# Retention's last three steps laid into the first expert block, and half of the first-layer expert weights split during the projections

## The chip, the cores and the metric

The kernel runs on one core of a Trainium2 chip. The metric is the device time of one execution in microseconds (us), here the median of several runs. The engines are TensorE (PE; its weight loads are listed apart as PEld), VectorE (DVE), ScalarE (ACT), GpSimd (POOL) and the queue that issues most transfers (SP).

## The reference, cut to what matters

The input is 16 sequences of 256 tokens with 128 channels. Layer 0 is causal attention and a top-2 mixture of experts. Layer 1, cut here to what the change touches, is a retention block and a dense mixture of eight experts with gates:

```python
# retention, 8 heads of 16 channels
scores = jnp.einsum('bnhd,bmhd->bhnm', q, k) * D[None]      # D: decay, causal
ret = jnp.einsum('bhnm,bmhd->bnhd', scores, v)
ret = (ret - mu) * jax.lax.rsqrt(var + EPS)                 # per head
out = (gated * sigmoid(gated) + ret * gn_w + gn_b) @ W2     # gated = x @ W1
# experts, all eight for every token
probs = softmax(x @ Wr + br)                                # kept up to 0.8 of the sum
h = relu(einsum('bth,ehf->betf', x, W1) + b1)               # F = 512
y = einsum('betf,efh->beth', h, W2) + b2
x = x + retention + einsum('bte,beth->bth', gate, y)
```

## The kernel before

Each engine runs its own program, written out in the order in which its instructions are issued; the engines meet only in semaphores (`wait_ge` and `then_inc`). An instruction that waits holds up all that stands behind it on its engine. Layer 1 has three stages.

**Projections**, 16 steps b, one for each sequence: TensorE turns the normalised x, ACT copies its high part, DVE its low part into `x_hl`, TensorE multiplies with the high and low parts of the weights, ACT takes the SiLU of the gate and normalises three sequences ahead (`parts`, `step1`). The middle steps are a loop; steps 0 to 3 and 12 to 15 are written out. POOL has no work here.

**Retention**, steps s = 0 to 20 in `run_steps` (B + 1 + TAIL1 = 21). Sequence s passes through it as through a pipeline. TensorE in step s: the scores of s (`scores1`), the weighting of s - 1 (`weigh1`), the turn of z of s - 3 (`turn_z`), the turn of the heads of s - 1 (`turn1`), the projection of s - 4 (`project1`). DVE: the masks of s (line 1334), the heads of s - 2 (`normalise_heads`, z in line 1313), the addition to x of s - 4 (`add_retention`, line 1320), the square sums of s - 1 (line 1326). ACT: copies of scores, the copy of o, the deviations, `put_heads`, `put_turned`. POOL: two operations on z (lines 690 and 692) in step b, which follow DVE's z of its step s = b + 1. Beside these run the gates: DVE compares the probabilities (s = 3 to 8), POOL multiplies the result into `order` in eight parts (b = 8 to 15, line 713), DVE sums them in five parts (`sum_before`, s = 12 to 16), `keep_experts` follows at s = 16; TensorE turns the gates at s = 17, into a half of a memory bank whose other half `add_retention` reads; ACT copies them to `gT`; SP writes them to memory and reads them back as rows spread over all partitions, `gate_b`, one transfer for each expert.

Also beside these, the first-layer expert weights `w1` are prepared, one of eight experts in every two steps: SP loads `w_raw` and `w1_first`, POOL subtracts the one from the other (`centre`, line 674), ACT copies the high part (line 960), POOL subtracts that to get the low part (line 697). `w_raw` has two buffers, so the load of expert e waits for the low part of expert e - 2. The second-layer weights `w2` go through the same two buffers: DVE casts the high part (`split_weights`, line 1379), POOL subtracts (`low_w2`, line 704).

Steps 16 to 20 make no new scores. TensorE fills them with the first four `hidden` products of the experts.

**Experts**, eight blocks j of 512 tokens, each with 32 units m (8 experts by 4 chunks). `hidden(j, m)` is a group of three matmuls (line 1638), ACT and DVE split its result into a high part `f_h` (line 892) and a low part `f_l` (line 1385), `output(j, m)` is again three matmuls (line 1859), of which the third needs `f_l`. TensorE runs `hidden` three units ahead. After four units DVE weighs the expert's result with its row of gates:

```python
dve.wait_ge(y_mm, j * UNITS + e * FC + FC)
dve.wait_ge(gate_in[e], j * 16 + 16)
```

The first block is written out, so that w2 can be prepared in it. Its first `output` waits for the low part of w2 of expert 0.

Of the kernel before, what the change touches and what calls it, by code (L numbers as in the profile page):

```python
# [10 lines left out]
ALU = mybir.AluOpType  # L11
# [49 lines left out]
def build(nc, a, out):  # L61
    ctx = ExitStack()
    with ctx:
# [224 lines left out]

        def run_steps(step):

            for s in range(B + 1 + TAIL1):
                step(s)

        def pair_added(b):
# [82 lines left out]
        ps_zt = ps[:, 7, S:2 * S]  # L377
        EARLY, LATE = slice(0, NT * 3 // 4), slice(NT * 3 // 4, NT)
        TAIL0 = 4
        TAIL1 = 4  # L380
        SUMS = 5
        PARTS = 8


        def ps_t(u): return ps[:, 4 * u, 0:S]
# [17 lines left out]
        def _(sp):  # L403
# [119 lines left out]
            for u in range(2):  # L523
                sp.wait_ge(w1_lo, E - 1 + u)
                load_raw("w2_e", u, u)


            sp.wait_ge(gt_put, 1)
# [10 lines left out]
                sp.wait_ge(x2_done, j + 1)  # L539
                sp.dma_start(out[ds(j * BLK, BLK)].rearrange("(t p) d -> p t d", p=P), x[:, ds(j * TPB, TPB), :]).then_inc(out_done, 16)  # L540
            for e in range(E):
                if e in (2, 4):
                    for n in (e, e + 1):
                        sp.wait_ge(w2_lo, n - 1)
                        load_raw("w2_e", n, n % 2)
                load_gate(0, e)
# [17 lines left out]
        def _(pool):  # L564
# [93 lines left out]
            run_groups(slot, tail=TAIL0)  # L658


            def values(b):

                for k in range(2):
                    last = nc.gpsimd.tensor_copy(v1_ring[:, b % 2, :, :, :].rearrange("p t (h k) d -> p t h k d", k=2)[:, :, :, k, k * HD1:(k + 1) * HD1],
                                                 v1[:, b * TB:(b + 1) * TB, 0:D].rearrange("p t (h k d) -> p t h k d", k=2, d=HD1)[:, :, :, k, :])
                last.then_inc(v1_here, 1)
            pool.wait_ge(lg1_put, B + CREDIT)
            pool.wait_ge(sg_put, B)

            def centre(e, v):  # L670

                pool.wait_ge(raw_in[v], e // 2 * 16 + 16 if isinstance(e, int) else (e - v) * 8 + 16)
                pool.wait_ge(first_in, e * 16 + 16)
                nc.gpsimd.tensor_tensor(w_raw[:, v, :], w_raw[:, v, :], w1_first[:, :], ALU.subtract).then_inc(centred, 1)

            nc.gpsimd.memset(v1_ring[:, :, :, :, :], 0.0).then_inc(padded, 1)
            pool.wait_ge(padded, 1)
            for b in range(2):
                values(b)
            centre(0, 0)  # L680

            def step(b):
                e = b // 2
                if 1 <= b and b + 1 < B:
                    pool.wait_ge(pv1_done, 2 * b)
                    values(b + 1)
                if b >= 1:
                    pool.wait_ge(z_a, b)
                    tiles = z[:, (b - 1) % 2, :, :]
                    nc.gpsimd.tensor_tensor(tiles, tiles, gn_w[:, :].unsqueeze(1).broadcast_to([P, TB, D]), ALU.mult).then_inc(z_b, 1)  # L690
                    pool.wait_ge(z_b, b)
                    nc.gpsimd.tensor_tensor(tiles, tiles, sg[:, (b - 1) * TB:b * TB, :], ALU.add).then_inc(z_done, 1)
                if b % 2 == 1 and b + 1 < B:
                    centre(e + 1, (e + 1) % 2)
                if b % 2 == 0 and b < B:
                    pool.wait_ge(w1_hi, e + 1)
                    nc.gpsimd.tensor_tensor(r32(w1_l[:, e, :]), w_raw[:, e % 2, :], w1_h[:, e, :], ALU.subtract).then_inc(w1_lo, 1)
            def put_ones(some, parts):
                for i in parts:
                    nc.gpsimd.memset(x_hl[0:1, i, some], 1.0 - i).then_inc(ones_put, 1)  # L700
# [3 lines left out]
                nc.gpsimd.tensor_tensor(r32(w2_l[:, e, :]), w_raw[:, e % 2, :], w2_h[:, e, :], ALU.subtract).then_inc(w2_lo, 1)  # L704

            for b in range(B + 1):
                step(b)
                if b == 3:
                    put_ones(slice(0, BLK), (0, 1))
                if 8 <= b < 8 + PARTS:  # L710
                    pool.wait_ge(gates_done, b - 7)
                    tiles = slice((b - 8) * (NT // PARTS), (b - 7) * (NT // PARTS))
                    nc.gpsimd.tensor_tensor(order[:, tiles, :, :], order[:, tiles, :, :],
                                            p1[:, tiles, :].unsqueeze(2).broadcast_to([P, NT // PARTS, E, E]), ALU.mult).then_inc(gates_done, 1)
                if b >= B - 1:
                    low_w2(b - (B - 1))


            def add_expert(j, e):
# [19 lines left out]
        def _(act):  # L739
# [126 lines left out]
            def parts(b, v):  # L866
# [7 lines left out]
                if more(b, 3):  # L874
                    act.wait_ge(tr_done, B + b + 2)
                    normalise(b + 3, 1 - u)

            def step1(b, v):
                parts(b, v)
                if isinstance(b, int) and b == 3:  # L880

                    act.wait_ge(std_ready, B + 2)
                    nc.scalar.activation(warm[:, :], std[:, 0:1], ACT.Silu)
# [50 lines left out]
            def step(s):  # L934
                if s < B:
                    act.wait_ge(s1_done, s + 1)
                    for i in (2 * s, 2 * s + 1):
                        if i >= 3:
                            act.wait_ge(pv1_done, i - 2)
                        nc.scalar.activation(sc[:, i % 3, :, 2 * P:3 * P].rearrange("p (c x) t -> p c x t", x=2), rectangle(i % 2), ACT.Copy).then_inc(copied, 1)  # L940
                if s + 1 < B:
                    halve(s + 1)
                if 0 <= s - 1 < B:
                    evacuate1(s - 1)
                if 0 <= s - 2 < B:
                    deviation_of(s - 2)
                if s == B + 1:
                    act.wait_ge(gt_mm, 1)
                    nc.scalar.activation(gT[:, :], ps_o1, ACT.Copy).then_inc(gt_put, 1)
                if 0 <= s - 1 < B:  # L950
                    put_heads(s - 1)
                if 0 <= s - 3 < B:
                    put_turned(s - 3)
                if s == 1:
                    act.wait_ge(pick_d, 2)
                    nc.scalar.activation(p1_x[:, 1, :, :], p1_x[:, 0, :, :], ACT.Exp).then_inc(pick_e, 1)
                if s % 2 == 1 and s < B:
                    e = s // 2
                    act.wait_ge(centred, e + 1)
                    nc.scalar.activation(r32(w1_h[:, e, :]), w_raw[:, e % 2, :], ACT.Copy).then_inc(w1_hi, 1)  # L960
                if 0 <= s - B - 2 < AHEAD:
                    hidden_unit(0, s - B - 2)
            run_steps(step)

            def body(j):
                for m in range(AHEAD if known_block(j) == 0 else 0, UNITS):
                    hidden_unit(j, m)
            run_blocks(act, body)

# [2 lines left out]
        def _(dve):  # L972
# [355 lines left out]
            def heads_step(s):  # L1328
# [15 lines left out]
                if 3 <= s < 9:  # L1344
                    for j in ((0, 1), (2,), (3,), (4,), (5, 6), (7,))[s - 3]:
                        compare(j)
                if 0 <= s - (B - 4) < SUMS:
                    sum_before(s - (B - 4))
                if 0 <= s - 1 < B:
                    square_sums(s - 1)  # L1350
                if s == B:
                    keep_experts()
                if s == B + 1:
                    dve.wait_ge(pv1_done, 2 * B)
                    split_weights(0)
                if s == B + 3:
                    split_unit(0, 0)
                    split_weights(1)
                if s == B + 4:
                    split_unit(0, 1)  # L1360


# [62 lines left out]

            def finish(j):
                dve.wait_ge(acc_turned, j + 1)
                tiles = x[:, ds(j * TPB, TPB), :]
                nc.vector.tensor_tensor(tiles, tiles, ps[:, 6, :].rearrange("p (t c) -> p t c", t=TPB), ALU.add).then_inc(x2_done, 1)
            dve.wait_ge(x_attn, 2 * B)  # L1430

            def body(j):
                for m in range(2 if known_block(j) == 0 else 0, UNITS):
                    split_unit(j, m)
                    if known_block(j) == 0 and m % FC == 3 and m // FC + 2 < E:
                        split_weights(m // FC + 2)
                    if m % FC == 2:
                        if m >= 6:
                            gate_expert(j, (m - 6) // FC)
                        elif known_block(j) != 0:  # L1440
                            gate_expert(j - 1, E - 1)
                    if m == 8 and known_block(j) != 0:
                        finish(j - 1)
# [10 lines left out]
        def _(pe):  # L1454
# [366 lines left out]
            def step(s):  # L1821
                if s < B:
                    scores1(s)
                if s == B:
                    pe.wait_ge(masked, 2 * B)
                    pe.wait_ge(copied, 2 * B)
                if 0 <= s - B <= AHEAD:
                    hidden(0, s - B)
                if 0 <= s - 1 < B:
                    weigh1(s - 1, 0)  # L1830
                    weigh1(s - 1, 1)
                if 0 <= s - 3 < B:
                    turn_z(s - 3)
                if 0 <= s - 1 < B:
# [35 lines left out]
            def body(j):  # L1870
                for m in range(UNITS):

                    if (known_block(j) != 0 or m > 0) and (known_block(j) != NB - 1 or m + AHEAD < UNITS):
                        hidden(j, m + AHEAD)
                    output(j, m)
                    if m == 4 and known_block(j) != 0:
                        turn_sum(j - 1)
# [74 lines left out]
```

## Time and profile before

| quantity | us |
|---|---|
| median of 3 runs | 826.07 |
| lowest and highest run | 824.61, 826.63 |
| the profiled execution | 826.96 |
| its span in the trace | 825.2 |
| projections | 338 to 371 |
| retention, steps 0 to 15 | 371 to 451 |
| its last steps | 451 to 469 |
| first expert block | 469 to 516 |
| the other seven | 516 to 825 |

The span is the time between the first and the last record of the trace; what the execution took beyond it lies before and after. All times in the rows are microseconds from the span's start. The borders of the stages are rounded.

### The profile page before, as it was taken

To read this page: it belongs to the slowest core of one execution; us is meant where nothing else is said; L and a number is where in the kernel's file an instruction comes from. 1 tells how busy PE (TensorE), PEld (TensorE's weight loads), DVE (VectorE), ACT (ScalarE), POOL (GpSimd) and SP (SyncE) were. 2 spreads that over 40 slices of the span, in tenths; PEclk is the share of its full clock that TensorE was granted. 3 is DMA by queue.
4 is the path that set the end of the run, shared out by engine and by line. 5 is a ranking of instruction groups with operands and counts; after the bars stand their busy time and mean duration, and the time that the engine had idled before them with its cause. 6 is when DMAs were issued, how large, how long until landed. Compare 5 with 4: busy or idle time off the path is not lost.

```text
span 825.2 us, 17724 instructions
## 1 busy us (share of the span) xinstructions
PE 746.4 (90%) x6148; PEld 584.2 (71%) x6148; DVE 556.5 (67%) x1076; ACT 421.2 (51%) x788; POOL 312.0 (38%) x399
## 2 busy tenths in 40 slices
PE   4767888998999999787889699999999999999997
PEld 3644555676876666685666488888888888888886
DVE  4956789864566787575988576666666666666565
ACT  4724345555456666775766244444444444444442
POOL 1752247552064867003768445121212121212211
PEclk9987789999999999896999799999999999999999
DMA  5773446343025552000211272211112111212100
GB/s 182 213 227 107 135 141 235 109 118 92 8 95 148 172 167 57 17 1 27 65 51 45 72 164 53 64 52 45 56 51 64 44 57 51 64 38 64 51 14 13
DMA packets 58130, 70.71 MB, mean 86 GB/s; under 512 B 6608, under 2 KB 37840, under 8 KB 58064
## 3 DMA queue, kind: packets, MB, share of 16 engines
q1 hardware_dynamic: 56320, 67.46, 27.3%
q0 software_dynamic: 1024, 2.10, 0.8%
q8 instruction: 41, 0.67, 0.3%
q10 hardware_dynamic: 720, 0.27, 0.1%
q14 instruction: 25, 0.20, 0.1%
HBM read 53.80 MB, written 15.86 MB: 84 GB/s over the span
## 4 chain that ended last, share of the span: by engine, by line
PE 76%; DVE 9%; issue 4%; DMA 4%; ACT 3%; POOL 2%; SPq 2%; ACTq 0%; DVEq 0%
PE ps L1638 24%; PE ps L1859 21%; PE ps L1566 3%; PE ps L1747 3%; PE ps L1549 3%; PE ps L1514 2%; PE ps L1497 2%; DMA q_st<-m_neg 2%; PE ps L1546 2%; PE ps L1702 2%; DVE m L1164 1%; PE ps L1667 1%; PE ps L1768 1%; PE ps L1572 1%; PE ps L1510 1%
## 5 line engine op out<-in xcount | busy, mean ns | idle before, releaser
L892 ACT ACTIVATE f_h<-ps 128x512 fp32r<-128x512 f32 x256 | 152.9, 598 | 197.4 <-PE ps L1638 197.4
L1385 DVE SCALAR_TENSOR_TENSOR f_l<-ps,f_h 128x512 fp32r<-128x512 f32 x256 | 176.1, 691 | 114.5 <-ACT f_h L892 113.3
L1638 PE MATMUL ps<-x_hl,w_h 128*128 (+1 forms) x512 | 201.3, 393 | 0.0
L724 POOL TENSOR_TENSOR acc<-acc,yt 128x512 f32<-128x512 f32 x55 | 70.9, 1289 | 249.9 <-DVE yt L1423 249.9
L808 ACT ACTIVATE probs<-ps 128x1536 f32<-128x1536 f32 x64 | 92.9, 1451 | 68.7 <-PE ps L1549 68.7
L1638 PEld LDWEIGHTS ps<-x_hl,w_h 128*128 128x128 f32 x512 | 96.8, 189 | 19.8
L1859 PE MATMUL ps<-f_l,w_h 128*128 128x512 f32 x256 | 99.9, 390 | 0.3 <-DVE f_l L1385 0.3
L1638 PE MATMUL ps<-x_hl,w_l 128*128 (+1 forms) x256 | 100.1, 391 | 0.0
L1859 PE MATMUL ps<-f_h,w_h 128*128 128x512 f32 x256 | 100.0, 391 | 0.0
L1859 PE MATMUL ps<-f_h,w_l 128*128 128x512 f32 x256 | 99.8, 390 | 0.0
L633 POOL TENSOR_SCALAR_AFFINE_SELECT probs<-probs 128x512 f32<-128x512 f32 x96 | 64.4, 694 | 90.2 <-ACT probs L808 89.8
L1164 DVE TENSOR_REDUCE m<-ps 128x4 f32<-128x1024 f32 x64 | 77.7, 1215 | 4.9 <-PE ps L1514 4.7
L1859 PEld LDWEIGHTS ps<-f_l,w_h 128*128 128x128 f32 x256 | 48.1, 188 | 11.0 <-DVE f_l L1385 1.0
L1859 PEld LDWEIGHTS ps<-f_h,w_h 128*128 128x128 f32 x256 | 48.2, 188 | 10.0
L1859 PEld LDWEIGHTS ps<-f_h,w_l 128*128 128x128 f32 x256 | 48.2, 188 | 9.9
L1638 PEld LDWEIGHTS ps<-x_hl,w_l 128*128 128x128 f32 x256 | 48.4, 189 | 9.5
L1251 DVE RECIPROCAL rden<-ps 128x8 f32<-128x8 f32 x64 | 13.2, 206 | 55.7 <-PE ps L1667 55.6
L1159 DVE TENSOR_REDUCE m<-ps 128x4 f32<-128x512 f32 x64 | 43.6, 681 | 5.8 <-PE ps L1501 5.8
L1334 DVE TENSOR_TENSOR sc<-ps,upto 128x1024 f32<-128x1024 f32 x32 | 37.7, 1217 | 9.0 <-PE ps L1747 8.8
L1566 PE MATMUL ps<-probs,v_ring 128*16 128x256 f32 x512 | 41.7, 399 | 2.2 <-DVE wv_tok L1253 2.2
L1423 DVE SCALAR_TENSOR_TENSOR yt<-ps,b,gate_b 128x512 f32<-128x512 f32 x56 | 41.6, 743 | 1.4 <-PE ps L1859 1.4
L1514 PE MATMUL ps<-k_st,q_st 72*128 72x256 bf16 x256 | 42.1, 290 | 0.0
(226 smaller groups left out, 1400.6 us busy)
## 6 DMA issues: line engine op xcount, KB each, us to landing
gate_b<-gate_rows SPq DMA_DIRECT2D x64, 256.0 KB, 3.2
k_st<-qk_parts SPq DMA_DIRECT2D x32, 288.0 KB
q_st<-qk_parts SPq DMA_DIRECT2D x96, 96.0 KB
qk_parts<-qk_p SPq DMA_DIRECT2D x16, 384.0 KB, 2.8
y_tok<-zero SPq DMA_DIRECT2D x8, 512.0 KB, 3.6
w_raw<-in_w_e SPq DMA_DIRECT2D x16, 256.0 KB, 2.8
x_rows<-xn_ring SPq DMA_DIRECT2D x16, 128.0 KB, 2.6
w_up<-in_w_up SPq DMA_DIRECT2D x8, 256.0 KB, 2.8
```

Source lines behind the costliest of these rows:

```text
L633: nc.gpsimd.affine_select(tiles, tiles, pattern=[[0, GH], [1, P]], compare_op=ALU.is_ge, fill=0.0, base=0, channel_multiplier=-1)\
L724: nc.gpsimd.tensor_tensor(acc[:, :], acc[:, :], yt[:, e % 2, :], ALU.add).then_inc(summed, 1)
L808: nc.scalar.activation(probs[:, at(g, 2), :, :], ps[:, 3:6, :], ACT.Exp, scale=float(D) ** -0.5)\
L892: nc.scalar.activation(r32(f_h[:, m % 4, :]), ps[:, m % 4, :], ACT.Relu).then_inc(f_hi, 1)
L1159: nc.vector.tensor_reduce(m8[:, at(g, 2), :, 0], ps[:, first, :].rearrange("p (h k) -> p h k", h=GH), AX.X, ALU.max).then_inc(early_max, 1)
L1164: nc.vector.tensor_reduce(m8[:, at(g, 2), :, 1], ps[:, first + 1:first + 3, :].rearrange("p c (h k) -> p (c h) k", h=2), AX.X, ALU.max).th ...
L1385: nc.vector.scalar_tensor_tensor(out=r32(f_l[:, m % 4, :]), in0=ps[:, m % 4, :], scalar=0.0, in1=f_h[:, m % 4, :], op0=ALU.max, op1=ALU.su ...
L1423: nc.vector.scalar_tensor_tensor(out=acc[:, :] if e == 0 else yt[:, e % 2, :], in0=ps[:, 4 + e % 2, :], scalar=b2[:, e:e + 1], in1=gate_b[ ...
L1514: last = nc.tensor.matmul(dst(1 + h // 2)[:, h % 2 * S:(h % 2 + 1) * S], qs[0:R0, h, P:S], ks[0:R0, h, :], start=False, stop=True, skip_gr ...
L1566: nc.tensor.matmul(ps_o[32 * h:32 * h + 2 * HD0, :], v_ring[:, u, 0, k * GH + h, :], probs[:, at(g, 2), 1 + h // 2, h % 2 * S:(h % 2 + 1) ...
L1638: last = nc.tensor.matmul(dst, r32(lhs[i]), r32(rhs[j]), start=(k == 0), stop=(k == 2))
L1859: last = nc.tensor.matmul(ps[:, 4 + e % 2, :], r32(w[i]), r32(fs[:, m % 4, :]), start=(c == 0 and k == 0), stop=(c == FC - 1 and k == 2))
```

## The change

The retention loop ends with step 16. Steps 17, 18 and 19 become part of the first expert block: on DVE and ACT ahead of units 4, 7 and 10, on TensorE two units earlier (2, 5 and 8). In step 16 TensorE issues `weigh1(15)` first and then three `hidden` products, ACT splits them, and DVE prepares w2 of experts 0 and 1 and the first two low parts. POOL's parts of `order` and DVE's sums come one step earlier, `keep_experts` comes at s = 15. Experts 0 to 3 of w1 are centred and split during the projections (ACT's copy at b = 1, 2, 12 and 13), experts 4 to 7 one in every four steps of retention. SP loads w2 of experts 2 and 3 before it waits for the gates.

```diff
@@ constants
-        TAIL1 = 4
+        TAIL1 = 3
+        IN_PROJECTIONS = (1, 2, B - 4, B - 3)
+        RETENTION_ENDS = (4, 7, 10)
@@ run_steps
-            for s in range(B + 1 + TAIL1):
+            for s in range(B + 1):
@@ SP
+            for n in range(2, 4):
+                sp.wait_ge(w2_lo, n - 1)
+                load_raw("w2_e", n, n % 2)
             sp.wait_ge(gt_put, 1)
...
-                if e in (2, 4):
+                if e == 4:
@@ POOL
+            centre(0)
+            for e in range(1, len(IN_PROJECTIONS)):
+                centre(e)
+                low_w1(e - 1)
+            low_w1(len(IN_PROJECTIONS) - 1)
...
-            centre(0, 0)
...
-                if b % 2 == 1 and b + 1 < B:
-                    centre(e + 1, (e + 1) % 2)
-                if b % 2 == 0 and b < B:
-                    pool.wait_ge(w1_hi, e + 1)
-                    nc.gpsimd.tensor_tensor(r32(w1_l[:, e, :]), w_raw[:, e % 2, :], w1_h[:, e, :], ALU.subtract).then_inc(w1_lo, 1)
+                if b % 4 == 0 and b < B:
+                    centre(E // 2 + b // 4)
+                if b % 4 == 2:
+                    low_w1(E // 2 + b // 4)
...
             for b in range(B + 1):
+                if b == B:
+                    low_w2(1)
                 step(b)
...
-                if 8 <= b < 8 + PARTS:
-                    pool.wait_ge(gates_done, b - 7)
+                if 7 <= b < 7 + PARTS:
+                    pool.wait_ge(gates_done, b - 6)
...
-                if b >= B - 1:
-                    low_w2(b - (B - 1))
+                if b == B - 1:
+                    low_w2(0)
@@ ACT, projections
+            def high_w1(e):
+                act.wait_ge(centred, e + 1)
+                nc.scalar.activation(r32(w1_h[:, e, :]), w_raw[:, e % 2, :], ACT.Copy).then_inc(w1_hi, 1)
+
             def step1(b, v):
                 parts(b, v)
+                if isinstance(b, int) and b in IN_PROJECTIONS:
+                    high_w1(IN_PROJECTIONS.index(b))
@@ ACT, retention
+                if s == B:
+                    for m in range(AHEAD):
+                        hidden_unit(0, m)
                 if 0 <= s - 1 < B:
                     put_heads(s - 1)
...
-                if s % 2 == 1 and s < B:
-                    e = s // 2
-                    act.wait_ge(centred, e + 1)
-                    nc.scalar.activation(r32(w1_h[:, e, :]), w_raw[:, e % 2, :], ACT.Copy).then_inc(w1_hi, 1)
-                if 0 <= s - B - 2 < AHEAD:
-                    hidden_unit(0, s - B - 2)
+                if s % 4 == 1 and s < B:
+                    high_w1(E // 2 + s // 4)
@@ ACT, experts
+                    if known_block(j) == 0 and m in RETENTION_ENDS:
+                        step(B + 1 + RETENTION_ENDS.index(m))
                     hidden_unit(j, m)
@@ DVE, retention
-                if 0 <= s - (B - 4) < SUMS:
-                    sum_before(s - (B - 4))
+                if 0 <= s - (B - 5) < SUMS:
+                    sum_before(s - (B - 5))
+                if s == B - 1:
+                    keep_experts()
+                if s == B:
+                    dve.wait_ge(pv1_done, 2 * B)
+                    split_weights(0)
+                    split_unit(0, 0)
                 if 0 <= s - 1 < B:
                     square_sums(s - 1)
                 if s == B:
-                    keep_experts()
-                if s == B + 1:
-                    dve.wait_ge(pv1_done, 2 * B)
-                    split_weights(0)
-                if s == B + 3:
-                    split_unit(0, 0)
                     split_weights(1)
-                if s == B + 4:
                     split_unit(0, 1)
@@ DVE, experts
+                    if known_block(j) == 0 and m in RETENTION_ENDS:
+                        heads_step(B + 1 + RETENTION_ENDS.index(m))
                     split_unit(j, m)
@@ TensorE, retention
-                if s == B:
-                    pe.wait_ge(masked, 2 * B)
-                    pe.wait_ge(copied, 2 * B)
-                if 0 <= s - B <= AHEAD:
-                    hidden(0, s - B)
                 if 0 <= s - 1 < B:
                     weigh1(s - 1, 0)
                     weigh1(s - 1, 1)
+                if s == B:
+                    for m in range(AHEAD):
+                        hidden(0, m)
@@ TensorE, experts
-                    if (known_block(j) != 0 or m > 0) and (known_block(j) != NB - 1 or m + AHEAD < UNITS):
+                    if known_block(j) == 0 and m + 2 in RETENTION_ENDS:
+                        step(B + 1 + RETENTION_ENDS.index(m + 2))
+                    if known_block(j) != NB - 1 or m + AHEAD < UNITS:
                         hidden(j, m + AHEAD)
                     output(j, m)
```

## Rows read from the trace of the kernel before

**Rows 1.** The page's chain that ended last, shares of the span by engine:

```profile
PE 76%; DVE 9%; issue 4%; DMA 4%; ACT 3%; POOL 2%; SPq 2%; ACTq 0%; DVEq 0%
```

**Rows 2.** Windows, TensorE's end of retention: borders, length, busy by engine, clock, DMA:

```profile
451.00:469.00 18.00, 10.40 (x72) 7.51 (x71) 6.67 (x18) 6.28 (x17) 8.21 (x11) 0.77 0.11 34
...
456.00:460.00 4.00, 0.89 (x6) 0.70 (x6) 1.60 (x5) 1.22 (x4) 2.13 (x3) 1.00 0.10 36
...
464.00:467.00 3.00, 1.85 (x7) 1.13 (x7) 0.00 (x0) 0.63 (x2) 1.82 (x3) 0.50 0.18 44
```

**Rows 3.** Timeline of DVE, s = 14 to 17: start, duration, instruction [idle before]:

```profile
446.57 0.43 DVE L1313 TENSOR_TENSOR z<-ret,rs 128x256 f32<-128x256 f32 x1
...
448.61 2.36 DVE L1334 TENSOR_TENSOR sc<-ps,upto 128x1024 f32<-128x1024 f32 x2 [0.30 <-PE ps L1747]
...
451.16 0.43 DVE L1313 TENSOR_TENSOR z<-ret,rs 128x256 f32<-128x256 f32 x1
...
455.16 0.55 DVE L1400 TENSOR_REDUCE p_x<-order 128x48 f32<-128x384 f32 x1 [3.24 <-POOL order L713]
455.63 0.41 DVE L1326 TENSOR_REDUCE ss<-sq 128x16 f32<-128x256 f32 x1
...
456.70 0.43 DVE L1313 TENSOR_TENSOR z<-ret,rs 128x256 f32<-128x256 f32 x1
...
459.45 0.62 DVE L1400 TENSOR_REDUCE p_x<-order 128x56 f32<-128x448 f32 x1 [1.99 <-POOL order L713]
...
462.31 0.41 DVE L1320 TENSOR_TENSOR x<-x,ps 128x256 f32<-128x256 f32 x1
```

**Rows 4.** Timeline of POOL, the end of retention:

```profile
458.01 0.72 POOL L692 TENSOR_TENSOR z<-z,sg 128x256 f32<-128x256 f32 x1
...
463.14 1.28 POOL L704 TENSOR_TENSOR w_l<-w_raw,w_h 128x512 fp32r<-128x512 f32 x1 [3.73 <-DVE w_h L1379]
```

**Rows 5.** Timeline of TensorE, the end of retention and the first expert units:

```profile
462.87 0.66 PE L1842 MATMUL ps<-ident,gates 128*128 128x128 f32 x2 [3.20 <-DVE x L1320]
...
465.95 0.69 PE L1789 MATMUL ps<-ident,z 128*128 128x128 f32 x2 [1.15 <-POOL z L692]
466.44 1.06 PE L1800 MATMUL ps<-w_a,zT 128*128 128x128 f32 x4
...
469.29 0.77 PE L1859 MATMUL ps<-f_h,w_h 128*128 128x512 f32 x1
...
471.22 0.40 PE L1638 MATMUL ps<-x_hl,w_h 128*128 128x512 f32 x1
...
480.10 0.39 PE L1859 MATMUL ps<-f_h,w_h 128*128 128x512 f32 x1
```

**Rows 6.** Waits, 371 to 480: who waited for whom, total, times, longest:

```profile
ACT sc L940 <- PE ps L1747: 17.0, 14, 4.0
```

**Rows 7.** Timeline of ACT, in the projections and at retention's step 1:

```profile
344.46 0.39 ACT L869 ACTIVATE sg<-ps 128x256 f32<-128x256 f32 x1 [0.24 <-PE ps L1638]
...
346.19 0.39 ACT L869 ACTIVATE sg<-ps 128x256 f32<-128x256 f32 x1 [0.29 <-PE ps L1638]
...
384.96 0.61 ACT L960 ACTIVATE w_h<-w_raw 128x512 fp32r<-128x512 f32 x1
385.49 1.07 ACT L940 ACTIVATE sc<-ps 128x512 f32<-128x512 f32 x2
```

**Rows 8.** Tile `w_raw`, time from a load's issue to its landing:

```profile
DMA to landing us min/median/max: 2.6/2.8/5.6
```

**Rows 9.** Line 1379, DVE's casts of w2: shortest, median and longest in ns:

```profile
L1379 DVE CAST w_h<-w_raw x8: 416/420/1397, 462.6 to 499.2; 128x512 fp32r<-128x512 f32 x8
```

**Rows 10.** Chain that ended last in order of time, one group at low clock:

```profile
467.50 1.28 PE ps L1638 x3
```

**Rows 11.** Timeline of SP, the first reads of the gate rows:

```profile
466.73 0.81 SPq L536 DMA_DIRECT2D gate_b<-gate_rows  x2
```

**Rows 12.** Tile `gate_b`, time from a load's issue to its landing:

```profile
DMA to landing us min/median/max: 3.0/3.2/8.1
```

More of the change, by code:

```diff
@@ L658, in _, with centre, low_w1 @@
             run_groups(slot, tail=TAIL0)
+            def centre(e):
+                pool.wait_ge(raw_in[e % 2], e // 2 * 16 + 16)
+                pool.wait_ge(first_in, e * 16 + 16)
+                nc.gpsimd.tensor_tensor(w_raw[:, e % 2, :], w_raw[:, e % 2, :], w1_first[:, :], ALU.subtract).then_inc(centred, 1)
+            def low_w1(e):
+                pool.wait_ge(w1_hi, e + 1)
+                nc.gpsimd.tensor_tensor(r32(w1_l[:, e, :]), w_raw[:, e % 2, :], w1_h[:, e, :], ALU.subtract).then_inc(w1_lo, 1)
+            centre(0)
[3 more added lines that the diff above has]
+            low_w1(len(IN_PROJECTIONS) - 1)
             def values(b):
@@ L668, in _ @@
             pool.wait_ge(sg_put, B)
[L670 to L674, printed above, removed]
             nc.gpsimd.memset(v1_ring[:, :, :, :, :], 0.0).then_inc(padded, 1)
@@ L679, in _ @@
                 values(b)
-            centre(0, 0)
             def step(b):
-                e = b // 2
                 if 1 <= b and b + 1 < B:
@@ L709, in _ @@
                     put_ones(slice(0, BLK), (0, 1))
-                if 8 <= b < 8 + PARTS:
-                    pool.wait_ge(gates_done, b - 7)
-                    tiles = slice((b - 8) * (NT // PARTS), (b - 7) * (NT // PARTS))
+                if 7 <= b < 7 + PARTS:
+                    pool.wait_ge(gates_done, b - 6)
+                    tiles = slice((b - 7) * (NT // PARTS), (b - 6) * (NT // PARTS))
                     nc.gpsimd.tensor_tensor(order[:, tiles, :, :], order[:, tiles, :, :],
                                             p1[:, tiles, :].unsqueeze(2).broadcast_to([P, NT // PARTS, E, E]), ALU.mult).then_inc(gates_done, 1)
-                if b >= B - 1:
-                    low_w2(b - (B - 1))
+                if b == B - 1:
+                    low_w2(0)
             def add_expert(j, e):
@@ L1427, in finish @@
                 dve.wait_ge(acc_turned, j + 1)
+                dve.wait_ge(x_attn, 2 * B)
                 tiles = x[:, ds(j * TPB, TPB), :]
                 nc.vector.tensor_tensor(tiles, tiles, ps[:, 6, :].rearrange("p (t c) -> p t c", t=TPB), ALU.add).then_inc(x2_done, 1)
-            dve.wait_ge(x_attn, 2 * B)
             def body(j):
                 for m in range(2 if known_block(j) == 0 else 0, UNITS):
+                    if known_block(j) == 0 and m in RETENTION_ENDS:
+                        heads_step(B + 1 + RETENTION_ENDS.index(m))
                     split_unit(j, m)
```

## The prediction

> **What bounds the kernel now.** I read the page's chain first: over the whole span the chain that ends last lies three quarters on TensorE, DVE has 9% and everything else less [rows 1]. So a change counts where TensorE stands still. The windows by stage show where that is: between 451 and 469 us TensorE is busy 10.40 of 18 us, and its granted clock averages 0.77, at the lower of its two levels (0.50, that is 1.2 of 2.4 GHz) between 464 and 467 [rows 2]. This is the stage the change rebuilds: the steps s = 16 to 20 of the retention loop, in which no new scores are made. Then I went through the engines' timelines of this stretch, DVE first. DVE starts the last masks at 448.61 and stands idle 3.24 us before the sum at 455.16, because it waits for POOL's product into `order`; then it works through the last heads and comes to x at 462.31 [rows 3]. POOL's own part is a pair of z operations and the split of w2 (1.28 us from 463.14) [rows 4]. On TensorE the first `output` of the experts starts at 469.29, though the weights for it were there at 464.42 (463.14 + 1.28): the steps queued ahead of it hold it up [rows 4, 5].
>
> From 471.22 on, TensorE is filled. 13 groups of three matmuls run from there to 480.10, so one group costs 0.683 us, and whatever moves this pattern earlier moves the end by as much [rows 5]. I therefore count one quantity: when `output(0, 7)` starts (480.10 before), plus the TensorE work of retention still owed at that point.
>
> **Part 1, half of w1's splits in the projections.** Four centrings and four subtractions leave POOL's retention loop, four copies leave ACT's. In the loop they buy nothing: the ACT copy that follows them waits for TensorE's scores in 14 of the steps, 17.0 us in all, and the split's copy lies in that idle time [rows 6]. I take 0; if every one had been exposed, 4 x 0.53 = 2.1 us would come back (0.53 is the start-to-start cost of such a copy, 384.96 to 385.49 [rows 7]).
> In the projections POOL is idle, so centring is free there. The loads for indices 0 and 1 are issued ahead of the projections and take 2.8 us each [rows 8], so ACT should find its data. ACT itself is nearly full. After b = 1 and b = 2 it gets a copy of 0.53 each, and the idle time before the next SiLU is 0.24 and 0.29 us [rows 7]: 2 x 0.53 - 0.24 - 0.29 = 0.53 us. Behind b = 3 ACT has table loads and no idle time, so this delay stays. At b = 12 and 13 no normalisation is left that TensorE waits for closely; I take 0. Term: **+0.5 us**; bounds 0 and 4 x 0.64 = 2.6 (four copies wholly exposed).
>
> **Part 2, sums one step earlier.** Now `sum_before(3)` at s = 14 needs the POOL product of the same step. The trace has this round trip without a split in it, from z at 456.70 to the sum at 459.45: 2.75 us; and with one, 451.16 to 455.16: 4.00 us [rows 3]. At s = 14 z still starts at 446.57, so the sum starts at 449.32. Sum and square sum follow (0.47 + 0.41), so the masks of s = 15 start at 450.20, not 448.61: a new wait of 1.6 us, behind which `weigh1(15)` is queued. Masks to z take 2.55: z at 452.75. The subtraction of expert 7 is still POOL's at this step, so the sum comes 4.00 later, 456.75. Now `keep_experts` stands ahead of the square sum, three operations of 256 elements (0.41 like the square sum, and 0.04 between): 0.62 + 3 x 0.45 gives 458.72. Square sum to z is 1.07 (455.63 to 456.70): z(14) at 459.79 [rows 3].
>
> **Part 3, the first output.** From z's start POOL ends the second z operation 2.03 later (456.70 to 458.73): 461.82. `low_w2(0)` needs 1.28: 463.10 [rows 3, 4]. There is a collision: DVE's cast of w2 falls on POOL's z operations now. The cast took 0.416 to 1.397 us, and the long one ran while POOL was in a long memset [rows 9]; I add a third of the spread, 0.35 (bounds 0 and 1.0). So `output(0, 0)` starts at about 463.5, 5.8 us earlier than 469.29.
> The Trainium skill (SBUF — State Buffer, Who interferes with whom) says that DVE and GpSimd share one port pair as a lock for a whole instruction, that a cast in a two-port mode takes it, and that the second to issue blocks fully. The spread of the cast in the rows agrees with it. By that rule both casts could wait out a whole POOL instruction; that is a rival below.
>
> **Part 4, what is laid in.** Before 463.5 TensorE has `weigh1(15)`, four `hidden` and one step's small work, done by about 459 (an estimate: `weigh1(15)` also waits for `add_retention(11)`, behind z at 452.75), and is then idle for some 4 us. After 4 us with 0.89 busy the clock went to 0.50 before [rows 2], so I cost the restart at the lower level, where a group takes 1.28 [rows 10]. output 0, hidden 4, output 1: 3 x 1.28, to 467.34. Step 17 comes now: turn_z 0.49 (465.95 to 466.44), the projection 1.06 plus 0.05, so `add_retention(13)` starts at 468.94; gates are transposed 0.56 after its start (462.31 to 462.87), 469.50, and take 0.31 [rows 3, 5]. What waits here is everything of the experts behind it on TensorE, 0.6 us. On DVE `add_retention(13)` stands behind the cast of expert 2, whose load can only be issued after `low_w2(0)`: 463.45 + 2.8 [rows 8] + 0.42, then 0.7 for z: ready at 467.4, hidden.
> From 469.81 at full clock: 6 groups (4.10) to 473.91; step 18's turn and projection, half of their low-clock time, 0.6; 5 groups (3.42): `output(0, 7)` at 477.93. Step 19's projection, 0.35, is still owed: 478.28 against 480.10. Term: **-1.8 us**.
>
> **Part 5, the gate rows.** Their transposition moves from 462.87, far ahead of use, to 469.50. Load issue follows 3.86 later (462.87 to 466.73 [rows 5, 11]): 473.36; landing 3.2 [rows 12]: 476.56. DVE waits there in `gate_expert(0, 0)`, with `add_retention(14)` and `split_unit(7)` queued behind: 0.7 + 0.4 + 0.7 gives 478.36 (x took 0.41; the 512 elements are an estimate, a quarter of the masks' 2.36 and 0.1 [rows 3]). The third matmul of `output(0, 7)` wants that at 477.93 + 0.46 = 478.39. It just fits: 0, but every us of a later landing is lost. SP's loads for experts 2 and 3 now stand before the gate wait; their conditions are met by about 465, so they hold nothing.
>
> **Sum.** +0.5 - 1.8 = -1.3 us. The profiled execution took 826.96 us (span 825.2 and 1.8 around it), so it would be 825.7; the median of the runs, 826.07, lies 0.9 below the profiled time, and less 1.3 it is **824.8 us**. The runs of before differ by 2.0 us; 0.3% (2.5 us: under 823.6 or over 828.5) is about what can be told from no change.
>
> **Rivals.**
> - *A, as above*: 824.8, its own range 823.7 to 826.0. Chance 0.45, all within 0.3%.
> - *B, TensorE's clock is up at the restart*, or recovers in the first microsecond. For it: from 456 to 460 TensorE was busy 0.89 of 4 us and the clock still full [rows 2]. Against it: the idle time is longer here. The three groups cost 0.683, but step 17 then waits for DVE (467.4 + 0.35 against 468.94): 1.2, and 0.2 on the gates. If ACT also hides one copy more, 823.1; 0.28, nearly all of it faster.
> - *C, the gate rows come late*, the case on the other side. For it: landings reached 8.1 us [rows 12], two w2 loads and three more gate loads are in flight, and the reserve is 0.03 us. Against it: the median is 3.2. The place is DVE's wait in `gate_expert(0, 0)`. At 5.6 us it gives 824.8 + 2.4 = 827.2; from 7.0 on the kernel is slower by over 0.3% (at 8.1, 829.7). Chance 0.14, of it 0.06 slower.
> - *D, the moved splits don't hide*: port collisions cost the full 1.0 on the first cast (+0.65), all four ACT copies are exposed (+2.1): up to 827.5. Against it: the idle gaps before each SiLU. 0.10, of it 0.02 slower.
> - *E, the change brings nothing at the tail*: the new wait at s = 14 and the longer queue at s = 15 eat the gain, because the first output comes 2 us later than in the sum through one more round trip of z by POOL (2.03): 826.8. For it: this stretch is one chain from DVE to POOL and back. Against it: I see no third such trip. 0.03.
>
> Faster 0.28, slower 0.08, same 0.64. The range goes from B with a run's spread under it to C's middle: 822.4 to 827.4.
>
> **What would show it.** Right: DVE idle some 2 us before a sum at s = 14; the first `output` about 5 us earlier relative to the last masks of before; TensorE low in the clock there; a wait of DVE in `gate_expert(0, 0)` that TensorE doesn't feel; projections 0.3 to 0.8 us longer; retention steps unchanged at their pace. Wrong: shorter retention steps (then POOL or ACT did bound them), a TensorE gap at unit 7 (C), or an ACT wait for `centred` at b = 1 or 2.

## The result and the profile after

The changed kernel takes **832.64 us** (median of 10 runs, 829.63 to 835.33) against 825.8 (10 runs, 823.3 to 828.95): ratio 1.0084, 95% interval 1.0065 to 1.0104. It is slower by some 7 us, and the forecast of 824.8 with its range up to 827.4 missed it on the wrong side. The profiled execution took 833.08 us, its span 830.9. (A ratio here is the one reported with the comparison; it isn't the quotient of the two medians.)

The page's chain that ended last, shares of the span by engine; TensorE has lost three points since [rows 1], and POOL and ACT have gained one each:

```profile
PE 73%; DVE 9%; DMA 5%; issue 4%; ACT 4%; POOL 3%; SPq 1%; ACTq 0%; DVEq 0%; POOLq 0%
```

Windows of the kernel after (borders, length, busy time by engine PE, PEld, DVE, ACT, POOL, then clock, DMA):

```profile
451.00:469.00 18.00, 11.72 (x173) 8.59 (x164) 10.82 (x21) 8.62 (x23) 8.65 (x15) 1.00 0.05 15
...
409.00:412.00 3.00, 3.00 (x52) 2.67 (x51) 1.90 (x5) 1.02 (x3) 2.05 (x4) 0.61 0.01 3
...
471.00:474.00 3.00, 2.96 (x7) 2.38 (x8) 2.38 (x5) 0.00 (x0) 1.27 (x1) 0.52 0.39 111
474.00:477.00 3.00, 2.40 (x14) 1.89 (x14) 1.13 (x4) 0.31 (x2) 2.10 (x3) 0.92 0.19 64
```

The stretch of [rows 2], 451 to 469, now holds steps that still make scores: everything is later. So the time was lost ahead of the part that was rebuilt for the tail. The waits from 371 to 470 (total, times, longest) name the place:

```profile
ACT sc L960 <- PE ps L1769: 18.9, 11, 4.0
...
ACT w_h L894 <- POOL w_raw L670: 7.2, 3, 2.7
DVE p_x L1420 <- POOL order L727: 5.1, 2, 3.3
```

The first row is that of [rows 6]: 14 waits of ACT for scores have become 11. The second is new: in three steps ACT waits in `high_w1` for POOL's centring. The timeline of ACT shows all three, at s = 5, 9 and 13:

```profile
403.07 0.48 ACT L948 ACTIVATE zT<-ps,gn_b 128x256 f32<-128x256 f32 x1
406.22 0.63 ACT L894 ACTIVATE w_h<-w_raw 128x512 fp32r<-128x512 f32 x1 [2.68 <-POOL w_raw L670]
406.76 1.06 ACT L960 ACTIVATE sc<-ps 128x512 f32<-128x512 f32 x2
...
430.26 0.63 ACT L894 ACTIVATE w_h<-w_raw 128x512 fp32r<-128x512 f32 x1 [2.18 <-POOL w_raw L670]
...
451.79 0.63 ACT L894 ACTIVATE w_h<-w_raw 128x512 fp32r<-128x512 f32 x1 [2.29 <-POOL w_raw L670]
```

And POOL's timeline shows what it does in the first of them:

```profile
403.28 0.73 POOL L703 TENSOR_TENSOR z<-z,gn_w 128x256 f32<-128x256 f32 x1 [1.34 <-DVE z L1334]
404.08 0.87 POOL L705 TENSOR_TENSOR z<-z,sg 128x256 f32<-128x256 f32 x1
404.91 1.28 POOL L670 TENSOR_TENSOR w_raw<-w_raw,w_first 128x512 f32<-128x512 f32 x1
```

ACT is free at 403.55 (403.07 + 0.48). The centring it needs stands behind POOL's two z operations and ends at 406.19. Queued behind the waiting copy on ACT are the copies of the next scores (406.76) and, behind those, `o`, which TensorE has to turn. TensorE's timeline shows it idle for 2.26 us there, ahead of its next scores, and for 1.76 and 1.87 us at the other two waits:

```profile
405.85 0.44 PE L1811 MATMUL ps<-ident,z 128*128 128x128 f32 x2
408.55 0.44 PE L1802 MATMUL ps<-ident,o 128*128 128x128 f32 x2 [2.26 <-ACT o L925]
...
454.11 0.44 PE L1802 MATMUL ps<-ident,o 128*128 128x128 f32 x2 [1.87 <-ACT o L925]
```

The chain that ended last, in order of time, shows the second half of the price: the scores after the first wait, those of a step without one, and the scores after the second wait:

```profile
409.43 2.66 PE ps L1769 x48
...
415.64 1.55 PE ps L1769 x48
...
433.47 2.78 PE ps L1769 x48
```

After the idle time the granted clock averages 0.61 in 409 to 412, near the lower of its two levels, and the 48 matmuls take 1.1 us longer. The third wait is different: TensorE was idle 1.87 us, but the clock stayed up behind it (1.00 in the window from 451 to 469 above).

DVE's timeline gives the pace of the steps by the start of their masks, first in the kernel before:

```profile
404.70 2.34 DVE L1334 TENSOR_TENSOR sc<-ps,upto 128x1024 f32<-128x1024 f32 x2
...
409.15 2.36 DVE L1334 TENSOR_TENSOR sc<-ps,upto 128x1024 f32<-128x1024 f32 x2
```

And in the kernel after, down to the first expert block:

```profile
402.77 0.42 DVE L1334 TENSOR_TENSOR z<-ret,rs 128x256 f32<-128x256 f32 x1
...
404.64 2.34 DVE L1355 TENSOR_TENSOR sc<-ps,upto 128x1024 f32<-128x1024 f32 x2
...
412.13 2.53 DVE L1355 TENSOR_TENSOR sc<-ps,upto 128x1024 f32<-128x1024 f32 x2 [1.20 <-PE ps L1769]
...
454.29 0.25 DVE L1332 RECIPROCAL rs<-sd 128x16 f32<-128x16 f32 x1 [1.43 <-ACT sd L931]
...
457.34 0.55 DVE L1420 TENSOR_REDUCE p_x<-order 128x48 f32<-128x384 f32 x1 [1.88 <-POOL order L727]
458.13 2.35 DVE L1355 TENSOR_TENSOR sc<-ps,upto 128x1024 f32<-128x1024 f32 x2
...
464.69 0.62 DVE L1420 TENSOR_REDUCE p_x<-order 128x56 f32<-128x448 f32 x1 [3.26 <-POOL order L727]
468.35 0.84 DVE L1399 CAST w_h<-w_raw 128x512 fp32r<-128x512 f32 x1
470.04 1.24 DVE L1399 CAST w_h<-w_raw 128x512 fp32r<-128x512 f32 x1
...
483.90 0.75 DVE L1443 SCALAR_TENSOR_TENSOR acc<-ps,b,gate_b 128x512 f32<-128x512 f32 x1 [3.81 <-DMA gate_b<-gate_rows]
```

From 404.64 to 412.13 is 7.49 us; the same two masks of before are 4.45 apart. The masks of s = 5 start at 400.2 in both traces; the last ones start at 458.13, 9.5 us after those of before [rows 3]. By the starts of the masks, the first wait lengthens its two steps by 3.6 us and the second by 3.0. The third holds DVE for 1.43 us (for the deviations, which ACT makes behind its wait), and the wait of a sum at s = 14, which the forecast had at 1.6, comes on top (1.88 idle): together 3.0, about half each. TensorE's timeline at the tail, with the ninth `output` of before ahead of it:

```profile
481.46 0.39 PE L1859 MATMUL ps<-f_h,w_h 128*128 128x512 f32 x1
```

```profile
471.05 0.78 PE L1879 MATMUL ps<-f_h,w_h 128*128 128x512 f32 x1 [4.12 <-POOL w_l L716]
...
485.64 0.50 PE L1879 MATMUL ps<-f_l,w_h 128*128 128x512 f32 x1 [0.30 <-DVE f_l L1405]
...
487.11 0.40 PE L1879 MATMUL ps<-f_h,w_h 128*128 128x512 f32 x1
```

The first `output` comes 12.92 us after the last masks (471.05 - 458.13); before it was 20.68 (469.29 - 448.61 [rows 3, 5]). The last row is the ninth `output`: 487.11, against 481.46 in the trace of before, 5.65 later, as the span is 5.7 longer. The loss is complete there. From the ninth `output` to the end of the span each of the ten traces of this document takes 343.7 to 343.8 us.

The first layer, which nobody changed, puts the start of layer 1 anywhere from 329.8 to 337.2 us in these profiles, so traces are compared by stages: **projections**, from layer 1's first normalisation on ACT to retention's first `q_odd`; **steps**, from there to the last masks (the first half of them, where the two halves are listed apart); **turn**, from those to the first `output`; **laid in**, from that to the ninth; **last three** is the sum of steps, turn and laid in. Worked out from the timelines, one trace of each kernel, in us:

| kernel | projections | steps | turn | laid in | last three |
|---|---|---|---|---|---|
| before | 37.19 | 77.98 | 20.68 | 12.17 | 110.83 |
| after | 37.26 | 86.89 | 12.92 | 16.06 | 115.87 |
| e1_centre_earlier | 37.76 | 78.35 | 12.91 | 17.04 | 108.30 |
| e2_split_alone | 37.46 | 87.42 | 21.66 | 12.04 | 121.12 |
| e3_laid_in_alone | 37.45 | 79.95 | 12.90 | 16.18 | 109.03 |
| e8_one_late | 36.54 | 81.60 | 12.90 | 14.53 | 109.03 |
| e4_by_step_7 | 37.79 | 78.38 | 11.66 | 15.53 | 105.57 |
| e5_sums_no_wait | 36.54 | 76.58 | 11.75 | 15.77 | 104.10 |
| e6_order_early | 35.89 | 77.61 | 10.36 | 14.61 | 102.58 |
| e7_w2_earlier | 37.66 | 77.57 | 8.65 | 14.74 | 100.96 |

### The profile page after: what moved, and what is told of

It reads as the page before. It is cut to its first block, busy times and chain, and to the rows that moved or that the text cites. A ratio compares the mean times of both kernels' runs of the same rounds, so it can differ in the third digit from the quotient of the medians.

```text
span 830.9 us, 17730 instructions
## 1 busy us (share of the span) xinstructions
PE 745.9 (90%) x6148; PEld 584.3 (70%) x6148; DVE 557.4 (67%) x1076; ACT 419.6 (50%) x788; POOL 312.3 (38%) x399
## 4 chain that ended last, share of the span: by engine, by line
PE 73%; DVE 9%; DMA 5%; issue 4%; ACT 4%; POOL 3%; SPq 1%; ACTq 0%; DVEq 0%; POOLq 0%
PE ps L1660 22%; PE ps L1879 21%; PE ps L1588 3%; PE ps L1571 3%; PE ps L1769 3%; PE ps L1536 2%; PE ps L1519 2%; DMA q_st<-m_neg 1%; PE ps L1568 1%; PE ps L1724 1%; PE ps L1689 1%; DVE m L1185 1%; PE ps L1594 1%; PE ps L1532 1%; PE ps L1523 1%
## 5 line engine op out<-in xcount | busy, mean ns | idle before, releaser
L1355 DVE TENSOR_TENSOR sc<-ps,upto 128x1024 f32<-128x1024 f32 x32 | 37.8, 1216 | 10.1 <-PE ps L1769 9.8
```

## The experiments

The theories. **W**: the loss is ACT's three waits for a centring of its own step. Before, `centre(e + 1)` ran at odd b, one step ahead of the `high_w1` that reads it; after, `centre(E // 2 + b // 4)` runs at b = 4, 8, 12, and ACT's copy of the same expert at s = 5, 9, 13 falls into the same stretch of time. The rivals: **L**, the laid-in steps cost more than they give; **P**, the four splits delay the projections; **S**, the sums' waits for POOL's product are what the tail and the last steps lose. e1 to e4 ran together (before: 824.85 us, 25 runs), e5 to e8 together (before: 826.65, 23 runs); each ratio is to the runs of before of its own group.

**e1_centre_earlier**: the kernel after, with the centring of experts 5 to 7 one step earlier.

```diff
-                if b % 4 == 0 and b < B:
-                    centre(E // 2 + b // 4)
+                if b == 0 or b % 4 == 3 and b + 1 < B:
+                    centre(E // 2 + (b + 1) // 4)
```

> Theory W: what costs is ACT's wait for the centring of experts 5, 6 and 7, which POOL now does in the very step in which ACT copies (2.7, 2.2 and 2.3 us in the trace, 8.0 us on the pace of the steps with what follows). POOL centres one step earlier here, all else is as in the changed kernel: no such wait is left, 832.6 - 8.0 = 824.6 us. Rival L (the laid-in steps: late gate rows, DVE and POOL in each other's way): nothing of that is touched, 832 us. Rival P (the splits in the projections): 832 us as well.

Measured: 822.94 us, ratio 0.9966 (0.9935 to 0.9997). The steps take 78.35 us instead of 86.89; no wait for the centring is left. The timeline of ACT at s = 5:

```profile
407.01 0.48 ACT L948 ACTIVATE zT<-ps,gn_b 128x256 f32<-128x256 f32 x1
407.37 0.64 ACT L894 ACTIVATE w_h<-w_raw 128x512 fp32r<-128x512 f32 x1
408.49 0.60 ACT L960 ACTIVATE sc<-ps 128x512 f32<-128x512 f32 x1 [0.48 <-PE ps L1769]
```

The copy follows at once and lies in ACT's wait for scores again, as the forecast had assumed. Two changed lines on POOL are worth the whole loss and a little more. L and P, by which this kernel stays at 832, fall here.

**e2_split_alone**: the kernel before, with only the new places of the w1 splits.

```diff
+        IN_PROJECTIONS = (1, 2, B - 4, B - 3)
...
+                if b % 4 == 0 and b < B:
+                    centre(E // 2 + b // 4)
+                if b % 4 == 2:
+                    low_w1(E // 2 + b // 4)
...
+                if s % 4 == 1 and s < B:
+                    high_w1(E // 2 + s // 4)
```

> The kernel before with the change to w1's splits alone; its retention end and order sums are untouched. Theory W: the three waits come here as well, 825.8 + 8.0 = 833.8 us, at least 831. Rival L: as before, 825.8 us. Rival P: slower too, but then the projections must be longer in its trace, not the steps 5, 9 and 13 of retention.

Measured: 836.16 us, ratio 1.0114 (1.0068 to 1.0159): the loss without any laid-in step. The waits have the same row:

```profile
ACT w_h L887 <- POOL w_raw L666: 7.1, 3, 2.7
```

The steps take 87.42 us, 9.4 more than before, for three waits. By the starts of the masks the waits cost 3.6, 3.0 and 3.5 us; the first masks come 0.6 sooner after the first `q_odd` than in before. The third wait is dearer than in the kernel after (1.5 there). TensorE was idle 1.87 us in both, but here the lower level followed (0.50 from 454 to 457), and the last masks wait for the slower scores. TensorE's and DVE's timelines:

```profile
452.77 0.69 PE L1791 MATMUL ps<-ident,o 128*128 128x128 f32 x2 [1.87 <-ACT o L918]
```

```profile
457.25 1.23 DVE L1345 TENSOR_TENSOR sc<-ps,upto 128x1024 f32<-128x1024 f32 x1 [1.63 <-PE ps L1758]
```

**e3_laid_in_alone**: the kernel after, with all splits of w1 in retention at the pace of before.

```diff
-        IN_PROJECTIONS = (1, 2, B - 4, B - 3)
+        IN_PROJECTIONS = ()
...
+                if b % 2 == 1 and b + 1 < B:
+                    centre(b // 2 + 1)
+                if b % 2 == 0 and b < B:
+                    low_w1(b // 2)
...
+                if s % 2 == 1 and s < B:
+                    high_w1(s // 2)
```

> The changed kernel with w1's splits all back in retention at the pace of before. Theory W: no wait at steps 5, 9, 13; from the traces the tail gives 3.9 us, the sum's wait at s = 14 takes 1.5, and with expert 7 centred just ahead of it 1.3 more: 825.8 - 3.9 + 1.5 + 1.3 = 824.7 us. Rival L: 832 us. Rival P: 825 us, like W.

Measured: 825.83 us, ratio 0.9997 (0.9970 to 1.0024). The total can't tell it from before. L, which had 832 here, falls again: the laid-in steps cost nothing that the total shows. In the stages it gives 1.8 us (109.03 against 110.83), the forecast's tail term, on one trace each; the ratio's interval holds that and zero alike.

**e8_one_late**: e1, with expert 5 alone centred late again, a dose of one.

```diff
-                if b == 0 or b % 4 == 3 and b + 1 < B:
+                if b in (0, 4, 7, 11):
```

> The kernel with the earlier centring (822.9 us), in which expert 5 alone is again centred in the step of its copy. Theory W: one of the three waits is back, 2.7 us of idle ACT and 3.5 us on the pace of the steps as in the changed kernel: 826.4 us. If the earlier centring had helped by something else than those waits, 823 us.

Measured: 827.84 us, ratio 1.0020 (0.9991 to 1.0048). Its waits from 371 to 470:

```profile
ACT w_h L894 <- POOL w_raw L670: 2.7, 1, 2.7
```

One wait of 2.7 us lengthens the steps by 3.25 us (81.60 against 78.35). The totals, each against its own runs of before, are 0.54% apart, 4.5 us, with intervals that allow 3.25. The kept trace of e8 is of its fastest run (823.2) and that of e1 of its slowest (828.81), so it is the stages that compare, not the spans. The last column hides the wait, 109.03 against 108.30, and TensorE's clock behind the first `output` is why. TensorE's timelines and the 3 us windows from there, e1 first:

```profile
466.26 0.80 PE L1879 MATMUL ps<-f_h,w_h 128*128 128x512 f32 x1 [4.13 <-POOL w_l L716]
```

```profile
466.26:469.26 3.00, 3.00 (x7) 2.42 (x8) 2.26 (x5) 0.00 (x0) 1.29 (x1) 0.50 0.39 103
```

```profile
462.27 0.50 PE L1879 MATMUL ps<-f_h,w_h 128*128 128x512 f32 x1 [2.53 <-POOL w_l L716]
```

```profile
462.27:465.27 3.00, 3.00 (x15) 2.38 (x15) 2.35 (x5) 0.00 (x0) 1.30 (x1) 1.00 0.39 109
```

After 4.13 us without work TensorE begins 7 matmuls in 3 us at 0.50; after 2.53 us it begins 15 at 1.00. The idle time is shorter in e8 because TensorE's work before it ran partly at the lower level (0.58 from 453.27 to 456.27; the same stretch of e1, 457.26 to 460.26, has 1.00) and so ended later. "Laid in" (17.04 and 14.53) differs by 2.5 us along with it; of all columns it is the least to be relied on.

**e4_by_step_7**: the kernel after, with w1 finished early: `centre(4)` ahead of the loop, the rest at the pace of before.

```diff
+            centre(E // 2)
...
+                if b % 2 == 1 and b < 6:
+                    centre(E // 2 + b // 2 + 1)
+                if b % 2 == 0 and b < 8:
+                    low_w1(E // 2 + b // 2)
...
+                if s % 2 == 1 and s < 8:
+                    high_w1(E // 2 + s // 2)
```

> The changed kernel; experts 4 to 7 are split one in two steps, as in the kernel before, and so done by step 7: no wait for centring, and the subtraction of expert 7 is no longer ahead of the product for the last sum at s = 15. Theory W: 824.6, and 1.25 less (the round trip of 2.75 in place of 4.00 us): 823.3 us. Rivals L and P: 831 to 832 us.

Measured: 823.13 us, ratio 0.9968 (0.9944 to 0.9992). The steps are e1's (78.38); the turn is 1.25 shorter, since POOL's subtraction for expert 7 no longer stands ahead of the last product. The total can't be told from e1. Two sums still wait for POOL:

```profile
452.22 0.55 DVE L1421 TENSOR_REDUCE p_x<-order 128x48 f32<-128x384 f32 x1 [1.89 <-POOL order L728]
...
458.32 0.62 DVE L1421 TENSOR_REDUCE p_x<-order 128x56 f32<-128x448 f32 x1 [2.01 <-POOL order L728]
```

**e5_sums_no_wait**: e4, with the five sums' borders moved so that the one at s = 14 needs no product of its own step.

```diff
-                tiles = slice(k * NT // SUMS, (k + 1) * NT // SUMS)
+                tiles = slice((0, 6, 12, 19, 24)[k], (6, 12, 19, 24, NT)[k])
```

> The kernel with experts 4 to 7 split by step 7 (823.1 us); the fourth sum takes five tiles instead of six and so needs no product of its own step. Theory S (the sum's wait at s = 14, 1.9 us of idle DVE, puts the last masks off by 1.5 us and with them all that follows): 821.6 us. Rival: the last sum at s = 15 waits for POOL anyway and takes the gain back, 823.1 us.

Measured: 821.45 us, ratio 0.9943 (0.9916 to 0.9969); steps 76.58, 1.8 below e4. Of this, 1.5 lie at the wait that left: the last masks start 4.60 us after the ones ahead of them, in e4 6.14. The turn is e4's (11.75 and 11.66), so the rival, by which the sum at s = 15 takes it back, falls.

**e6_order_early**: e4, with POOL's products made two a step, so that no sum waits.

```diff
-                if 7 <= b < 7 + PARTS:
...
+                for i in {7: (0,), 8: (1, 2), 9: (3, 4), 10: (5, 6), 11: (7,)}.get(b, ()):
...
+                    tiles = slice(i * (NT // PARTS), (i + 1) * (NT // PARTS))
```

> The same kernel (823.1 us) with POOL's products into order made two in a step and done by step 11, so that no sum waits. Theory S: the waits of 1.9 us at s = 14 and 2.0 us at s = 15 both go, the first output starts 3.5 us earlier: 819.6 us. Rival: the chain of z through POOL sets the pace there anyway, 822 to 823 us.

Measured: 819.78 us, ratio 0.9948 (0.9909 to 0.9987). No sum waits; the turn is 1.3 us shorter than e4's (10.36 against 11.66), the steps 0.8. Three stages together go from 105.57 over 104.10 to 102.58, and the turn didn't stay where the rival had it. In the traces S is a true cost; in the totals e4, e5 and e6 can't be told apart.

**e7_w2_earlier**: e6, with the split of expert 0's second layer one step earlier.

```diff
+                    dve.wait_ge(pv1_done, 2 * B - 2)
+                    split_weights(0)
...
-                    split_weights(0)
...
-                if b == B - 1:
+                if b == B - 2:
                     low_w2(0)
```

> As the kernel with the early order, and w2 of expert 0 is cast at s = 15 and split by POOL before z of 14, so that the first output does not wait for that split behind z: 1.3 us for the subtraction and 0.4 for the collision of DVE and POOL less, 817.9 us. Rival: the gate rows come no earlier than the gates are turned at step 17, DVE waits for them and takes it all back: 819.6 us.

Measured: 816.5 us, ratio 0.9873 (0.9833 to 0.9913), the best of all. The turn falls to 8.65. The rival said the gate rows would take it back. DVE does wait for them:

```profile
469.83 0.75 DVE L1445 SCALAR_TENSOR_TENSOR acc<-ps,b,gate_b 128x512 f32<-128x512 f32 x1 [3.26 <-DMA gate_b<-gate_rows]
```

Yet "laid in" stays at 14.74 (e6: 14.61), so the wait costs TensorE 0.1 at most, and the rival falls. How much of the 3 us between the medians of e6 and e7 is this edit isn't settled: the stages give 1.6.

## Why the prediction was wrong, step by step

**Part 1 failed**, at the sentence "I take 0" for the loop. It weighed what leaves the loop: four copies that lie in ACT's wait for scores anyway. It never asked what happens to the four that stay. For three of them the centring is new in its place: from one step ahead to the same step. The numbers to see it were in the forecast: from the start of DVE's z POOL ends its two z operations 2.03 later and needs 1.28 for the centring, so the centred data come some 3.3 us after z, 3.4 here (402.77 to 406.19), and ACT reaches the copy 0.8 after it (403.55). The list of what would prove it wrong looked for an ACT wait for `centred` at b = 1 and 2 in the projections, where there was none; it came at s = 5, 9 and 13. Price: 9.5 us until the last masks where 1.6 were forecast, so 7.9 us. Removing the waits alone shortens the steps by 8.5 us (e1), adding them alone lengthens them by 9.4 (e2), and one wait alone by 3.25 (e8). The forecast gave a slower kernel a chance of 0.08, all of it for reasons that were not this one.

**The projections' +0.5** measured +0.07 (37.26 against 37.19), which settles little: the kernels with this same code in the projections took 35.9 to 37.8. That P is not the loss is shown by e1, which keeps it.

**Part 2**, +1.6 at s = 14: measured, a wait of 1.88; without it (e5) the last masks come 1.5 us sooner after the ones ahead of them. Right. At s = 15 the wait is 3.26, and the sum starts 6.56 after the masks (464.69 - 458.13), forecast 6.55 (456.75 - 450.20).

**Part 3**: the forecast's way from the last masks to the first `output` is 13.3 us (463.5 - 450.2); measured 12.92. Of the collision I counted 0.35; the first cast was lengthened by 0.42 (0.84 against 0.42 alone), the second by 0.82. POOL's z operation ended at 468.90 (468.18 + 0.72), the subtraction at 470.99 (469.74 + 1.25); a whole cast of 0.42 behind each would end at 469.32 and 471.41, and the casts ended at 469.19 and 471.28. A third of the spread was a fair size for the first cast and too little for the second. The Trainium skill (SBUF — State Buffer, Who interferes with whom) has the second to issue block fully; this comes within 0.13 us of both ends. But the collision cost the first `output` nothing that the trace shows, so the term should have been 0: the cast ended at 469.19, while POOL was at its second z operation until 469.77 and began the subtraction only then. Without the 0.35 the forecast is 12.9, as measured.

**Part 4**, -1.8 with the 1.6 of Part 2 in it, so -3.4 from the last masks on. Measured to the ninth `output`: 28.98 against 32.85, -3.9. TensorE restarted after 4.12 us idle at the lower level (0.52 in 471 to 474), as forecast; what rival B assumed, a full clock there, was seen in e8, e6 and e7. The row that the forecast leaned on for this was read short: behind its 4 us with 0.89 busy (456 to 460) TensorE did nothing for another 2 us in the trace of before, and only from 462 on is the clock at 0.50.

**Part 5**: DVE waited 3.81 us for the gate rows, TensorE felt 0.30 to 0.5 (0.30 idle; the third matmul of that unit starts 0.92 after the first, 0.45 in the units around it). "It just fits" was right to within that.

The account closes: 7.9 in the steps, less 0.5 by which the way from the last masks was better than forecast (3.9 against 3.4), is 7.4 us; forecast -1.8 and measured +5.65 at the tail are 7.45 apart. All rivals stood at the tail or in the projections; D's "ACT copies exposed" is the nearest, but it priced the copies (0.53 each), not the wait ahead of them.

## What to carry to other kernels

When producer and consumer of a buffer are re-paced together, compare how many steps lie between them before and after, above all for the ones that "stay": halving their number can turn a lead of one step into none. Cost such a wait by what stands behind it in its engine's queue, and add the stretch at the lower clock that may follow: 2.2 to 2.7 us of waiting were 3.0 to 3.6 here where the lower level followed, and 1.5 in the one case where it didn't. A hidden operation is hidden only from the moment its input is there.

## What the hardware showed that was not expected

Idle stretches of 2.26 and 1.76 us on TensorE were followed by the lower level: 48 matmuls took 2.66 and 2.78 us instead of 1.55. One of 1.87 us was followed by it in e2 (0.50 in 454 to 457) and not in the kernel after (1.00 there); why isn't settled. Behind the first `output` the level goes roughly with the idle time ahead of it, by the same two views in every kernel that lays the steps in (clock over the 3 us from the first `output`):

| | after | e1 | e5 | e4 | e8 | e3 | e6 | e7 |
|---|---|---|---|---|---|---|---|---|
| idle ahead, us | 4.12 | 4.13 | 2.90 | 2.84 | 2.53 | 2.48 | 1.54 | 0 |
| clock | 0.51 | 0.50 | 0.62 | 0.51 | 1.00 | 0.67 | 1.00 | 1.00 |

Why e8 and e3 differ at nearly the same idle time wasn't settled. The table also suggests that a part of what e6 and e7 gain is the clock that stays up; no run separates it. DVE's casts of w2 beside a POOL instruction ended as if they had waited for it whole: six of them, two each in the kernel after, in e6 and (behind memsets) in before, end within 0.14 us of the end of the POOL instruction plus 0.42. Last, the unchanged first layer moves everything behind it by up to 7.5 us between these profiles (329.8 to 337.2), so differences of 2 to 3 us between variants are read from stages, while the totals overlap.
